# Attention with values and output projection one step later, transposes behind the projections, and a split output projection

## The diff under test

The product of probabilities and values is taken two steps after the scores, and the output projection three. Transposed probabilities and the sums of the exponentials get a second buffer. On TensorE the output projection moves between the second and the third side job, and all four transposes stand behind the fourth. The output projection takes the weights and the attention, each in a rounded high part and a low part, as three products in the format F32R where it was one product in F32. ScalarE writes the high part of the attention; VectorE subtracts it for the low part (split_attn). On VectorE the reciprocal of head 3 of the step before moves from behind the first head's maximum to behind the fourth's. The side jobs of t = 1 are now four pairs of q and k, and those of t = 2 two of v, the transposed input and the mixing products.

```diff
-        (("qk", 4), ("qk", 5), ("v", 1, 0), ("v", 1, 1)),
-        (("qk", 6), ("qk", 7), ("xT",), ("mix_rk",)),
+        (("qk", 4), ("qk", 5), ("qk", 6), ("qk", 7)),
+        (("v", 1, 0), ("v", 1, 1), ("xT",), ("mix_rk",)),
         (("qk", 0), ("qk", 1), ("mix_v",)))
...
-        total = sb("total", [P, GROUP, QB])
+        total = sb("total", [P, 2, GROUP, QB])
...
-        probsT = sb("probsT", [P, GROUP, CAUSAL])
-        attnT = sb("attnT", [P, 2, PAIRS_PER, TOKENS])
+        probsT = sb("probsT", [P, 2, GROUP, CAUSAL])
+        attnT_hi = sb("attnT_hi", [P, 2, PAIRS_PER * TOKENS], F32R)
+        attnT_lo = sb("attnT_lo", [P, 2, PAIRS_PER * TOKENS], F32R)
...
             def out_work(s):
-                u = s.back(2)
+                u = s.back(3)
                 if u.batch():
-                    wait(pe, attnT_done, u.groups())
+                    wait(pe, attnT_split, u.groups())
...
                     for j in range(PAIRS_PER):
-                        mm = pe.matmul(ps_out[:, 0:TOKENS], wo[:, PAIRS_PER * u.t + j, :], attnT[:, u.t % 2, j, :],
-                                       start=(u.t == 0 and j == 0), stop=(u.t == STEPS - 1 and j == PAIRS_PER - 1))
+                        pair = PAIRS_PER * u.t + j
+                        cols = slice(j * TOKENS, (j + 1) * TOKENS)
+                        mm = split_product(ps_out[:, 0:TOKENS], [w[:, pair, :] for w in wo_parts],
+                                           [a[:, u.t % 2, cols] for a in (attnT_hi, attnT_lo)],
+                                           first=pair == 0, last=pair == PAIRS - 1)
...
             def pv_work(s):
-                u = s.back(1)
+                u = s.back(2)
...
                 side_work(s, 0)
                 side_work(s, 1)
-                turn_head(s, 0)
-                turn_head(s, 1)
+                out_work(s)
                 side_work(s, 2)
-                turn_head(s, 2)
-                turn_head(s, 3)
                 side_work(s, 3)
...
-                out_work(s)
+                for k in range(GROUP):
+                    turn_head(s, k)
                 pv_work(s)
...
             def step_work(s):
-                u = s.back(2)
+                u = s.back(3)
                 if u.batch():
                     wait(act, pv_done, u.groups())
-                    act.copy(attnT[:, u.t % 2, :, :], ps_attn[:]).then_inc(attnT_done, 1)
+                    act.copy(attnT_hi[:, u.t % 2, :], ps_attn[:]).then_inc(attnT_hi_done, 1)
...
                 exp_head(s, 2)
+                side_work(s, 2)
                 copy_head(s, 1)
-                side_work(s, 2)
                 exp_head(s, 3)
...
+            def split_attn(s):
+                u = s.back(3)
+                if u.batch():
+                    wait(dve, attnT_hi_done, u.groups())
+                    dve.tensor_tensor(attnT_lo[:, u.t % 2, :], ps_attn[:], attnT_hi[:, u.t % 2, :].bitcast(F32),
+                                      ALU.subtract).then_inc(attnT_split, 1)
...
                 top_head(s, 0)
-                invert_head(u, 3)
                 top_head(s, 1)
+                split_attn(s)
                 top_head(s, 2)
                 top_head(s, 3)
+                invert_head(u, 3)
+                invert_head(s, 0)
+                norm_head(s, 0)
                 mix_work(s)
-                invert_head(s, 0)
+                invert_head(s, 1)
+                late_work(s)
                 copy_head(s, 0)
-                norm_head(s, 0)
-                invert_head(s, 1)
                 copy_head(s, 2)
                 copy_head(s, 3)
                 invert_head(s, 2)
-                late_work(s)
                 norm_head(s, 2)
```

More of the change, by code:

```diff
@@ L122, in build @@
         wo = sb("wo", [P, PAIRS, E])
+        wo_parts = [sb("wo_hi", [P, PAIRS, E], F32R), sb("wo_lo", [P, PAIRS, E], F32R)]
         bo = sb("bo", [E, 1])
@@ L210, in build @@
         pv_done = sem("pv_done")
-        attnT_done = sem("attnT_done")
+        attnT_hi_done = sem("attnT_hi_done")
+        attnT_split = sem("attnT_split")
+        wo_hi_done = sem("wo_hi_done")
+        wo_split = sem("wo_split")
         out_done = sem("out_done")
@@ L322, in step_work @@
                 norm_head(s, 1)
+                if s.number() == 0:
+                    pool.wait_ge(wo_hi_done, 1)
+                    pool.tensor_tensor(wo_parts[1][:], wo[:], wo_parts[0][:].bitcast(F32),
+                                       ALU.subtract).then_inc(wo_split, 1)
             run(pool, step_work)
@@ L328, in _, with split_product @@
             pe.wait_ge(consts_ready, CONSTS)
-            def split_product(out, weights, acts):
+            def split_product(out, weights, acts, first=True, last=True):
                 parts = ((0, 0), (0, 1), (1, 0))
                 for n, (a, b) in enumerate(parts):
-                    mm = pe.matmul(out, weights[a], acts[b], start=(n == 0), stop=(n == len(parts) - 1))
+                    mm = pe.matmul(out, weights[a], acts[b], start=first and n == 0,
+                                   stop=last and n == len(parts) - 1)
                 return mm
@@ L395, in turn_head @@
                         wait(pe, masked_done, s.heads(k))
+                    else:
+                        wait(pe, copied(k), s.back(2).copies(k))
                     for n in range(CAUSAL // P):
@@ L401, in out_work @@
             def out_work(s):
-                u = s.back(2)
+                u = s.back(3)
                 if u.batch():
-                    wait(pe, attnT_done, u.groups())
+                    wait(pe, attnT_split, u.groups())
+                    if u.number() is not None and u.number() == 0:
+                        pe.wait_ge(wo_split, 1)
                     if u.t == 0:
@@ L420, in pv_work @@
                     wait(pe, v_ready, u.count(4, 2 if u.t < 2 else 4))
-                    wait(pe, attnT_done, u.back(1).groups())
+                    wait(pe, attnT_split, u.back(1).groups())
                     for j in range(PAIRS_PER):
@@ L428, in pv_work @@
                                 mm = pe.matmul(ps_attn[at, queries], v[:, b, h * D:(h + 1) * D],
-                                               probsT[:, 2 * j + n, cols], start=(b == 0), stop=(b == QB - 1))
+                                               probsT[:, u.t % 2, 2 * j + n, cols], start=(b == 0), stop=(b == QB - 1))
                     mm.then_inc(pv_done, 1)
@@ L502, in exp_head @@
                                               bias=neg_top[:, k, b:b + 1], scale=-1.0,
-                                              accum_out=total[:, k, b:b + 1])
+                                              accum_out=total[:, s.t % 2, k, b:b + 1])
                     last.then_inc(exp_done, 1)
@@ L509, in copy_head @@
                     wait(act, turned, u.heads(k))
-                    wait(act, pv_done, u.back(1).groups())
-                    act.copy(probsT[:, k, :], ps_head[k][:, 0:CAUSAL]).then_inc(probsT_act, 1)
+                    wait(act, pv_done, u.back(2).groups())
+                    act.copy(probsT[:, u.t % 2, k, :], ps_head[k][:, 0:CAUSAL]).then_inc(probsT_act, 1)
             def step_work(s):
-                u = s.back(2)
+                u = s.back(3)
                 if u.batch():
                     wait(act, pv_done, u.groups())
-                    act.copy(attnT[:, u.t % 2, :, :], ps_attn[:]).then_inc(attnT_done, 1)
+                    act.copy(attnT_hi[:, u.t % 2, :], ps_attn[:]).then_inc(attnT_hi_done, 1)
                 exp_head(s, 0)
@@ L532, in step_work @@
                     upper_weights(2)
+                if s.number() == 0:
+                    act.wait_ge(weights_in, 16 * WEIGHT_LOADS)
+                    act.copy(wo_parts[0][:], wo[:]).then_inc(wo_hi_done, 1)
             run(act, step_work)
@@ L561, in invert_head @@
                         wait(dve, norm_pool, s.back(1).norms(k))
-                    dve.reciprocal(inv_total[:, k, :], total[:, k, :]).then_inc(inv_done, 1)
+                    dve.reciprocal(inv_total[:, k, :], total[:, s.t % 2, k, :]).then_inc(inv_done, 1)
             def norm_head(s, k):
@@ L576, in copy_head @@
                     wait(dve, turned, u.heads(k))
-                    wait(dve, pv_done, u.back(1).groups())
-                    dve.tensor_copy(probsT[:, k, :], ps_head[k][:, 0:CAUSAL]).then_inc(probsT_dve, 1)
+                    wait(dve, pv_done, u.back(2).groups())
+                    dve.tensor_copy(probsT[:, u.t % 2, k, :], ps_head[k][:, 0:CAUSAL]).then_inc(probsT_dve, 1)
+            def split_attn(s):
[4 more added lines that the diff above has]
+                                      ALU.subtract).then_inc(attnT_split, 1)
             def mix_work(s):
@@ L603, in mix_work, with late_work @@
                     last.then_inc(mean_done, 1)
+            def late_work(s):
+                if s.t == 2 and s.batch(1):
+                    wait(dve, xnT_hi_done, s.count(1, 2))
```

(2 more changed lines are left out.)

## The computation

```python
xn = layernorm(x)
q, k, v = split(einsum('bse,ehd->bshd', xn, qkv_w) + qkv_b)
probs = softmax(where(tril, q @ k.T / sqrt(64), very_negative))
attn = einsum('bhqk,bkhd->bqhd', probs, v)
a = einsum('bqhd,hde->bqe', attn, out_w) + out_b
x_prev = xn shifted by one token, zeros first
xr = mu_r * xn + (1 - mu_r) * x_prev ; xk = mu_k * xn + (1 - mu_k) * x_prev
f = sigmoid(xr @ W_r.T) * (square(relu(xk @ W_k.T)) @ W_v.T)
return x + a + f
```

## Baseline

| | |
|---|---|
| median of 3 runs | 550.83 us (548.61 to 550.99) |
| profiled execution | 549.37 us, span 547.5 us |
| TensorE matmul busy | 520.2 us, 95% |
| TensorE weight loads | 428.5 us, 78% |
| ScalarE busy | 438.7 us, 80% |
| VectorE busy | 381.7 us, 70% |
| GpSimd busy | 178.5 us, 33% |
| granted TensorE clock | 9 or more tenths in every slice |
| chain that ended last | TensorE 87%, ScalarE 5%, issue 5% |

### One profiled run, no edit

The page is one execution under the profiler, slowest core; times in us unless marked ns, Lnnn a source line. Parts: engine busy times, 40 slices in busy tenths (PEclk is TensorE's granted clock), DMA queues, the critical chain, the costliest instruction groups (busy, mean ns, idle before and its releaser), DMA issues.

```text
span 547.5 us, 15739 instructions
## 1 busy us (share of the span) xinstructions
PE 520.2 (95%) x4176; PEld 428.5 (78%) x4176; DVE 381.7 (70%) x2170; ACT 438.7 (80%) x1546; POOL 178.5 (33%) x365
## 2 busy tenths in 40 slices
PE   3899999999999999999999999999999999999997
PEld 2687888878887877878878877878878878877875
DVE  2857767767767767767667767768768667767755
ACT  4878879879788788879879788788879879789774
POOL 3223333323243233334224233233334324233222
PEclk9999999999999999999999999999999999999999
DMA  6000000100000000000000000000000001000000
GB/s 197 2 10 3 10 21 0 29 0 29 0 0 29 0 29 0 1 28 0 29 0 29 0 0 29 0 29 0 0 29 0 29 0 29 0 0 19 2 21 11
DMA packets 11455, 8.78 MB, mean 16 GB/s; under 512 B 1456, under 2 KB 11056, under 8 KB 11440
## 3 DMA queue, kind: packets, MB, share of 16 engines
q1 hardware_dynamic: 10864, 8.59, 5.3%
q10 hardware_dynamic: 576, 0.01, 0.1%
HBM read 6.50 MB, written 2.10 MB: 16 GB/s over the span
## 4 chain that ended last, share of the span: by engine, by line
PE 87%; ACT 5%; issue 5%; DVE 1%; DMA 1%; POOL 0%; SPq 0%; ACTq 0%
PE ps_side L333 27%; PE ps_head L386 17%; PE ps_attn L428 16%; PE ps_head L398 12%; PE ps_out L410 10%; ACT probs L501 2%; ACT qk L478 2%; PE ps_side L369 2%; PE ps_side L373 1%; PE ps_side L370 1%; DMA wqkv<-qkv_w 1%; PE ps_out L448 0%; DVE probs L569 0%; POOL probs L295 0%; DVE scores L552 0%
## 5 line engine op out<-in xcount | busy, mean ns | idle before, releaser
L501 ACT ACTIVATE probs<-scores,neg_top 128x128 f32<-128x128 f32 (+1 forms) x512 | 229.6, 455 | 65.0 <-DVE neg_top L552 64.9
L295 POOL TENSOR_TENSOR probs<-probs,inv_total 128x128 f32<-128x128 f32 (+1 forms) x256 | 125.5, 511 | 329.8 <-DVE inv_total L562 329.8
L552 DVE CUSTOM_DVE_ANT_0 scores<-ps_head,mask 128x128 f32<-128x128 f32 (+1 forms) x512 | 152.9, 352 | 97.1 <-issue 97.1
L478 ACT ACTIVATE qk<-ps_side,bias 128x256 f32<-128x256 f32 x256 | 105.3, 463 | 3.4 <-PE ps_side L333 3.4
L398 PE MATMUL ps_head<-ident,probs 128*128 128x128 f32 x768 | 104.6, 273 | 0.3 <-DVE neg_top L552 0.2
L428 PE MATMUL ps_attn<-probsT,v 128*64 128x256 f32 (+1 forms) x1024 | 97.3, 332 | 7.5 <-issue 7.5
L386 PE MATMUL ps_head<-qk 64*128 64x256 f32 (+1 forms) x1024 | 102.4, 340 | 0.0
L578 DVE COPY probsT<-ps_head 128x384 f32<-128x384 f32 x192 | 99.0, 543 | 4.1 <-PE ps_head L398 3.7
L428 PEld LDWEIGHTS ps_attn<-probsT,v 128*64 128x64 f32 x1024 | 65.6, 136 | 45.8 <-DVE probsT L578 18.7
L501 ACT ACTIVATION_READ_ACCUMULATOR probs<-scores,neg_top 128x1 f32 x512 | 101.0, 197 | 0.0
L386 PEld LDWEIGHTS ps_head<-qk 64*128 64x128 f32 x1024 | 84.1, 189 | 17.2 <-issue 11.2
(11 more groups left out here) (65 smaller groups left out, 646.7 us busy)
## 6 DMA issues: line engine op xcount, KB each, us to landing
x_in<-x SPq DMA_DIRECT2D x16, 128.0 KB, 2.2
x_res<-xT SPq DMA_DIRECT2D x16, 128.0 KB, 2.3
outT<-y SPq DMA_DIRECT2D x16, 128.0 KB, 1.8
wqkv<-qkv_w SPq DMA_DIRECT2D x2, 384.0 KB, 4.7
wqkv<-qkv_w SPq DMA_DIRECT2D x1, 768.0 KB, 6.9
wo<-out_w SPq DMA_DIRECT2D x1, 512.0 KB, 7.3
mix_wr<-w_r SPq DMA_DIRECT2D x1, 64.0 KB, 6.5
mix_wk<-w_k SPq DMA_DIRECT2D x1, 64.0 KB, 6.3
```

The costliest lines, as they stand in the source:

```text
L295: last = pool.tensor_tensor(block_probs, block_probs, inv_total[:, k, b:b + 1].to_broadcast([P, width]), ALU.mult)
L478: last = act.activation(qk[:, p, cols], out[:, cols], ACT.Identity, bias=bias[:, n, p:p + 1])
L501: last = act.activation(probs[:, s.t % 2, k, cols], scores[:, k, cols], ACT.Exp, bias=neg_top[:, k, b:b + 1], scale=-1.0, accum_out=total[ ...
L552: last = dve.tensor_tensor_reduce(scores[:, k, cols], ps_head[k][:, cols], mask[:, cols], -D ** -0.5, HIGHEST, ALU.add, ALU.min, neg_top[: ...
```

## Expected

The prediction took TensorE, busy 95% of the span, to bound the kernel. Its step changes summed to about +0.7 us per batch, over 16 batches 11 us on 550.8: 562 us, range 546 to 574.

## Timing with the edit

The kernel now needs 10.7% more time.

The changed kernel takes 609.1 us (607.9 to 610.2, four runs) against 550.8: a ratio of 1.107, 95% interval 1.105 to 1.109. It is slower, as forecast, but by 58 us where 11 were forecast, and outside the range.

The account below looks back on a forecast made before the run.

Parts of the forecast that it names:

- the chain of k_act: Step with mix_v: late reciprocal starts GpSimd near 4.1 us, k_act done near 5.6, TensorE waits 1.9; step 0.9 us later.
- the fourth side job: Steps with four projections: TensorE arrives near 4.4 us, the bank is emptied at 5.2; step 8.45 against 8.47 us.
- twelve transposes at 1.1 us: TensorE, each step's end: transposes put at about 1.1 us, ahead of values at 1.45, in the step sums.
- the step with the mixing products: The step whose first copies are shorter: it may gain 0.25 us.
- the saving: TensorE, output projections: 0.96 us per step become 0.72 as six products of rounded parts; lost in the fourth projection's wait.
- VectorE's added work: VectorE: 41 us of new work, said to fit its idle time.
- the price of the other side: If k_act comes before TensorE asks: mix_v step about 6.7 us, kernel about 530 us; chance of faster 0.16.

## Review

### Why the prediction was right in its mechanism and wrong in its size

**The main cause.** One line of the change put VectorE's reciprocal of the last head of the step before behind four heads' maxima and a new subtraction. GpSimd, which works in order, therefore normalised that head late and made k_act, the input of the product mix_v, late. TensorE, which now asked for k_act with nothing else to do, stood still for 1.9 us in each of 16 batches. With that line alone put back the kernel took 559.8 us, not 609.1: 49 us of the 58 hang on it. Filling the wait with useless products, k_act as late as ever, took 17 us off (591.9): this is the part of the 49 that was TensorE's clock, falling from 2.4 to 1.2 GHz behind the idle time. The other 32 are the wait itself (16 times 1.9 is 30).

**Where the size went wrong.** The forecast of 562 us was 47 short. The steps at full clock account for 23 of them, the lower clock in the periods between one k_act and the next for 13, and the start and the end, which the sum left out, for 11.

**Right: the chain of k_act.** The prediction had GpSimd start 4.1 us into the step, k_act done at 5.6 and a wait of 1.9. The trace has 4.07, 5.66 and 1.89.

**Right: the fourth side job.** The prediction had the fourth projection of a step start 5.25 us into it, held by the bank of PSUM that ScalarE empties, because the transposes no longer stood between. The trace has 5.25 in the step t = 0 and 5.10 in t = 1. With two transposes put back ahead of that job the kernel took 575.0 us, so this second wait was worth 34, partly through the clock, since fewer batches lost it.

**Wrong: twelve transposes at 1.1 us.** The prediction put the transposes of a step at that, and its sum closed three of the four steps with the term. They take 1.40 us at full clock. The trace of before had said so. Its step with mix_v has two groups of six transposes:

```profile
272.13 0.82 PE L398 MATMUL ps_head<-ident,probs 128*128 128x128 f32 x6
...
273.22 0.82 PE L398 MATMUL ps_head<-ident,probs 128*128 128x128 f32 x6
273.87 1.03 PE L410 MATMUL ps_out<-attnT,wo 128*128 128x256 f32 x4
```

The first is followed by mix_v at 272.78 and the second by the output projection at 273.87, 0.65 us after its start each time, 1.30 in all. An error of 0.3 in each of three steps is 0.9 us a batch, the larger part of the gap between the forecast +0.7 and the measured +2.26 us a batch at full clock. The rest is small terms. Mix_v started 5.80 us into its step, not near 5.6, and took 0.51 in place of 0.44; the terms of that step also add to 8.59, not 8.65. The fourth job took 0.80 in place of 0.65. The step t = 1 was measured against 8.47, the length of t = 0, but had taken 8.30 (285.32 to 293.62). And the step with the mixing products gained 0.06 (8.40 to 8.34), not 0.25.

**Missing: the clock.** The prediction priced a wait at its own length. Where the clock stayed high the step with mix_v took 9.16 us, half a microsecond above the 8.65 forecast; where it fell, 10.79. That happened in eight of 15 periods, 1.62 us each, 13 us, and once more at the end. The granted clock before was full everywhere, and the prediction carried it over to a schedule with a hole in it. The Trainium skill ("TensorE: Matmul & The Clock Gate", Part 1: The HAM clock gate) says that this clock follows how busy the array has been; the run with the hole filled, clock full in every full batch, agrees.

**Missing: the start and the end.** Only the steady batches were summed, and their +0.7 us was taken 16 times. The stretch up to the first k_act grew by 3.5 us and the one behind the last by 8.2, part of it the clock. Values and output a step later leave more work behind the last scores, and there the copy and subtraction of the attention are waited for in the open, three times 1.41 us.

**Right, and hidden: the saving.** The prediction said that TensorE's own work would shrink and that waits would eat it. With both waits taken away the kernel took 527.8 us, 4.1% less than before the change; the two together are worth 81 us, more than the loss of 58, because the change saves time under them. VectorE's added work did fit, as forecast: that run carries the subtraction in full.

**Wrong: the price of the other side.** The prediction said that with k_act in time the step with mix_v would fall to about 6.7 us and the kernel to about 530. With the reciprocal alone put back k_act did come in time and that step took 7.04 us, 0.3 more for the transposes, but the kernel took 559.8: the other three steps, held by the fourth job, took 26.0 us a batch, where they had taken 25.2 before the change.

### What to carry to other kernels

When an instruction is moved on an engine that is far from full, follow what it releases: here a reciprocal of 0.16 us on VectorE fed GpSimd, which fed TensorE. Taking filler work (the transposes) out from between two jobs that share a buffer lays the buffer's emptying bare. A wait on TensorE in the middle of dense work can cost nearly twice its length (here 1.89 us, and 1.62 more where the clock fell), so look at the granted clock of the stretch behind it, and count the first and the last step as well as the steady ones.

### What the runs showed of the hardware

An idle time of 1.9 us on TensorE, in the middle of products that kept it full, was enough to lower the clock behind it in about half of the batches (nine of 16: eight of the 15 periods and the last batch) and not in the others, though the schedule around it was the same.

VectorE's normalisation of a head took 1.10 us when GpSimd normalised another at the same time (295.10 to 296.20, beside GpSimd's 295.08 to 296.05), and 0.55 otherwise. The groups by line, of the changed kernel and then of the one with the reciprocal early, show the mean of it (count | busy us, mean ns | idle before):

```profile
L589 DVE TENSOR_SCALAR probs<-probs,inv_total 128x128 f32<-128x128 f32 (+1 forms) x256 | 107.6, 461 | 4.5
```

```profile
L589 DVE TENSOR_SCALAR probs<-probs,inv_total 128x128 f32<-128x128 f32 (+1 forms) x256 | 74.6, 333 | 4.5
```

GpSimd's own took 0.97 us either way; k_act, right behind it, took 0.66 in place of 0.61. The late reciprocal had put the two side by side, and VectorE's busy time fell by 40 us when it went back, 33 of them in these rows. The Trainium skill ("Advanced Engine Details and Errata", VectorE Performance Modes) notes that the second port of VectorE to SBUF is shared with GpSimd and that the two block each other in the modes that use it; these rows agree, with VectorE the one that gave way; that its normalisation ran in such a mode is not shown by any row.
